# A cross-attention kernel whose PSUM scores become 11 minus the score, with the bound moved behind the exponential

## The edit

TensorE's scores now arrive in PSUM as 11 minus the score: both halves of `M` are scaled with the opposite sign, and 11 is added to row 0, column 0 of every head. Before, a tile went Exp (ScalarE), bound to both sides in place (VectorE), rounding to `p_hi` (ScalarE), subtraction to `p_lo` (VectorE). After, it goes Relu (ScalarE), Exp of the negated value in place (ScalarE), bound below with rounding to `p_hi` (VectorE), and bound with subtraction to `p_lo` (VectorE). All probabilities carry the factor exp(-11), which the softmax divides out. On ScalarE the second instruction still runs one step after the first; on VectorE both now run two steps after the scores, at the place where only the subtraction ran. TensorE's reuse of a score buffer waits for the Relu instead of the Exp.

```diff
-                    nc.vector.tensor_scalar(heads(1), eight(score_ps[1]), HEAD_DIM ** -0.5, None,
+                    nc.vector.tensor_scalar(heads(1), eight(score_ps[1]), -HEAD_DIM ** -0.5, None,
                                             ALU.mult).then_inc(m_dve, 1)
...
+                    dve.wait_ge(m_act, 1)
+                    nc.vector.tensor_scalar(M[0:1, :, 0:1], M[0:1, :, 0:1], CLIP, None, ALU.add).then_inc(m_dve, 1)
...
-                    nc.scalar.mul(heads(0), eight(score_ps[0]), HEAD_DIM ** -0.5).then_inc(m_act, 1)
+                    nc.scalar.mul(heads(0), eight(score_ps[0]), -HEAD_DIM ** -0.5).then_inc(m_act, 1)
...
-                def high_p(T, parity, i):
+                def exponential(T, parity, i):
                     m = rows(i % TILES)
-                    act.wait_ge(clipped, T + 1)
-                    if since(T, since_buffer(i) - 1):
-                        act.wait_ge(pv_done, T - since_buffer(i) + 1)
-                    nc.scalar.copy(p_hi[i % P_BUFFERS][0:m, :], e_buffer(parity, i)[0:m, :]).then_inc(p_hi_ready, 1)
+                    act.wait_ge(relu_ready, T + 1)
+                    e = e_buffer(parity, i)[0:m, :]
+                    nc.scalar.activation(e, e, ACT.Exp, scale=-1.0).then_inc(exp_ready, 1)
...
-                            nc.scalar.activation(e_buffer(it.parity, i)[0:m, :], score_ps[i % 2][0:m, :], ACT.Exp).then_inc(exp_ready, 1)
+                            nc.scalar.activation(e_buffer(it.parity, i)[0:m, :], score_ps[i % 2][0:m, :], ACT.Relu).then_inc(relu_ready, 1)
...
-                            high_p(T - 1, it.parity, i - 1)
+                            exponential(T - 1, it.parity, i - 1)
...
-                def low_p(T, parity, i):
+                def split_p(T, parity, i):
+
                     m, k = rows(i % TILES), i % P_BUFFERS
+                    e = e_buffer(parity, i)[0:m, :]
+                    dve.wait_ge(exp_ready, T + 1)
+                    if since(T, since_buffer(i) - 1):
+                        dve.wait_ge(pv_done, T - since_buffer(i) + 1)
+                    nc.vector.tensor_scalar(p_hi[k][0:m, :], e, float(np.exp(-2 * CLIP)), None, ALU.max).then_inc(p_hi_ready, 1)
                     dve.wait_ge(p_hi_ready, T + 1)
-                    nc.vector.tensor_tensor(p_lo[k][0:m, :], e_buffer(parity, i)[0:m, :], p_hi[k][0:m, :].bitcast(f32),
-                                            ALU.subtract).then_inc(p_lo_ready, 1)
+                    nc.vector.scalar_tensor_tensor(p_lo[k][0:m, :], e, float(np.exp(-2 * CLIP)), p_hi[k][0:m, :].bitcast(f32),
+                                                   ALU.max, ALU.subtract).then_inc(p_lo_ready, 1)
...
                         if it.tiles and i >= 2:
-                            low_p(p * STEPS + i - 2, it.parity, i - 2)
+                            split_p(p * STEPS + i - 2, it.parity, i - 2)
                         side(it, i)
-                        if it.tiles:
-                            T, m = p * STEPS + i, rows(i % TILES)
-                            dve.wait_ge(exp_ready, T + 1)
-                            e = e_buffer(it.parity, i)[0:m, :]
-                            nc.vector.tensor_scalar(e, e, float(np.exp(-CLIP)), float(np.exp(CLIP)), ALU.max, ALU.min).then_inc(clipped, 1)
...
-                        pe.wait_ge(exp_ready, T - 1)
+                        pe.wait_ge(relu_ready, T - 1)
```

More of the change, by code:

```diff
@@ L511, in perceiver_kernel @@
         exp_ready = sem("exp_ready")
-        clipped = sem("clipped")
+        relu_ready = sem("relu_ready")
         p_hi_ready = sem("p_hi_ready")
@@ L824, in iteration @@
                         if it.tiles and i >= 1:
-                            high_p(T - 1, it.parity, i - 1)
+                            exponential(T - 1, it.parity, i - 1)
                         if it.front and i == 0:
-                            high_p(r * STEPS + (STEPS - 1), 1 - it.parity, STEPS - 1)
+                            exponential(r * STEPS + (STEPS - 1), 1 - it.parity, STEPS - 1)
                 run(act, iteration)
@@ L1001, in iteration @@
                         if it.front and i < 2:
-                            low_p(r * STEPS + STEPS - 2 + i, 1 - it.parity, STEPS - 2 + i)
+                            split_p(r * STEPS + STEPS - 2 + i, 1 - it.parity, STEPS - 2 + i)
                         if it.tiles and i >= 2:
-                            low_p(p * STEPS + i - 2, it.parity, i - 2)
+                            split_p(p * STEPS + i - 2, it.parity, i - 2)
                         side(it, i)
-                        if it.tiles:
-                            T, m = p * STEPS + i, rows(i % TILES)
-                            dve.wait_ge(exp_ready, T + 1)
-                            e = e_buffer(it.parity, i)[0:m, :]
-                            nc.vector.tensor_scalar(e, e, float(np.exp(-CLIP)), float(np.exp(CLIP)), ALU.max, ALU.min).then_inc(clipped, 1)
                         if it.front and i == LAG - 1:
```

## The computation

```python
# x: (32, 64, 128), ctx_1024: (32, 1601, 128); H = 16 heads, D = 64
q = (lat @ Wq)                      # 32 x 16 x 64 x 64
k, v = split(ctx @ Wkv)             # 32 x 16 x 1601 x 64
attn = einsum('bhnd,bhsd->bhns', q, k) * D ** (-0.5)
attn = clip(attn, -11.0, 11.0)
attn = softmax(attn)
out = einsum('bhns,bhsd->bhnd', attn, v) @ Wo + bo
x = x + out
x = x + self_attention(layernorm(x))
x = x + experts(layernorm(x))
```

## Baseline

| what | value |
|---|---|
| median of 3 runs | 1717.04 us (1716.42 to 1718.44) |
| span of the profiled execution | 1714.9 us |
| mean granted TensorE clock | 0.969 |
| TensorE matmul busy | 1591.0 us (93%) |
| VectorE busy | 1389.8 us (81%) |
| ScalarE busy | 1102.4 us (64%) |
| GpSimd busy | 958.5 us (56%) |
| chain that ended last | PE 56%, DVE 16%, POOL 14%, issue 10%, ACT 3% |

### One profiled run, no edit

One profiled execution on the slowest core, in us unless ns is written; L12 is line 12 of the kernel. 1 busy time (PEld: TensorE's weight loads), 2 busy tenths in 40 slices (PEclk: granted clock), 3 DMA queues, 4 the chain that ended last, 5 costly groups with the idle time before them and its releaser, 6 DMA issues.

```text
span 1714.9 us, 25376 instructions
## 1 busy us (share of the span) xinstructions
PE 1591.0 (93%) x7924; PEld 1290.5 (75%) x7924; DVE 1389.8 (81%) x2525; ACT 1102.4 (64%) x1396; POOL 958.5 (56%) x779
## 2 busy tenths in 40 slices
PE   7899999998999989899998999989899998999974
PEld 6677787787877778787787877868787787877853
DVE  6888888888888878888788888878888888887742
ACT  4666666676666766666676666767666676667631
POOL 5455755566664565655556664565656556673222
PEclk9999999999999999999999999999999999999985
DMA  3010101001110001011001111000111001000000
GB/s 152 20 35 33 35 33 36 2 34 37 33 37 32 15 25 34 36 33 37 12 24 36 34 36 34 15 23 34 37 33 37 19 16 35 34 15 13 16 15 2
DMA packets 21423, 52.26 MB, mean 30 GB/s; under 512 B 4329, under 2 KB 12690, under 8 KB 20882
## 3 DMA queue, kind: packets, MB, share of 16 engines
q1 hardware_dynamic: 21266, 50.32, 8.7%
HBM read 49.00 MB, written 1.18 MB: 29 GB/s over the span
## 4 chain that ended last, share of the span: by engine, by line
PE 56%; DVE 16%; POOL 14%; issue 10%; ACT 3%; DVEq 0%; ACTq 0%; POOLq 0%
PE out_ps L1025 20%; PE score_ps L1025 20%; POOL ctx L273 8%; DVE p_lo L836 7%; PE bank_a L1121 4%; POOL rstd L267 2%; PE bank_a L1190 2%; PE bank_b L1077 2%; POOL att L694 2%; POOL att L669 2%; DVE expo L1010 1%; DVE xt_lo L855 1%; PE bank_b L1110 1%; PE bank_a L1182 1%; PE bank_b L1182 1%
## 5 line engine op out<-in xcount | busy, mean ns | idle before, releaser
L836 DVE TENSOR_TENSOR p_lo<-expo,p_hi 128x1024 fp32r<-128x1024 f32 (+1 forms) x416 | 607.0, 1459 | 35.8 <-ACT p_hi L733 25.1
L819 ACT ACTIVATE expo<-score_ps 128x1024 f32<-128x1024 f32 (+1 forms) x416 | 427.3, 1027 | 247.9 <-PE score_ps L1025 246.5
L733 ACT CAST p_hi<-expo 128x1024 fp32r<-128x1024 f32 (+1 forms) x416 | 433.8, 1043 | 107.0 <-DVE expo L1010 96.6
L1010 DVE TENSOR_SCALAR expo<-expo 128x1024 f32<-128x1024 f32 (+1 forms) x416 | 360.0, 865 | 144.3 <-ACT expo L819 144.3
L273 POOL TENSOR_SCALAR ctx<-ctx,neg_mean,rstd 128x127 f32<-128x127 f32 (+1 forms) x416 | 334.1, 820 | 3.9
L1025 PE MATMUL score_ps<-q_hi,xt_hi 128*128 128x512 f32 (+1 forms) x832 | 297.6, 439 | 39.8 <-DVE q_lo L888 39.8
L1025 PE MATMUL out_ps<-p_hi,xh_hi 128*128 128x512 f32 (+1 forms) x832 | 270.5, 407 | 30.0 <-DVE p_lo L836 26.9
L1025 PE MATMUL out_ps<-p_lo,xh_hi 128*128 128x512 f32 (+1 forms) x832 | 264.1, 399 | 0.0
L1025 PE MATMUL score_ps<-q_hi,xt_lo 128*128 128x512 f32 (+1 forms) x832 | 263.1, 398 | 0.0
L1025 PE MATMUL score_ps<-q_lo,xt_hi 128*128 128x512 f32 (+1 forms) x832 | 262.9, 398 | 0.0
L1025 PE MATMUL out_ps<-p_hi,xh_lo 128*128 128x512 f32 (+1 forms) x832 | 261.8, 396 | 0.0
(11 more groups left out here) (181 smaller groups left out, 1906.4 us busy)
## 6 DMA issues: line engine op xcount, KB each, us to landing
ctx<-in_ctx SPq DMA_DIRECT2D x32, 768.0 KB
shared<-recip_row SPq DMA_DIRECT2D x32, 512.0 KB, 3.5
kept_sb<-in_kept SPq DMA_DIRECT2D x1, 1412.0 KB
once_sb<-in_once SPq DMA_DIRECT2D x1, 1161.0 KB, 8.1
project_sb<-in_project SPq DMA_DIRECT2D x1, 1090.0 KB, 5.3
ctx<-in_ctx SPq DMA_DIRECT2D x32, 32.5 KB
xq<-in_x SPq DMA_DIRECT2D x16, 64.0 KB, 3.8
res<-in_x SPq DMA_DIRECT2D x16, 64.0 KB, 3.6
```

The source lines that it names most:

```text
L733: nc.scalar.copy(p_hi[i % P_BUFFERS][0:m, :], e_buffer(parity, i)[0:m, :]).then_inc(p_hi_ready, 1)
L819: nc.scalar.activation(e_buffer(it.parity, i)[0:m, :], score_ps[i % 2][0:m, :], ACT.Exp).then_inc(exp_ready, 1)
L836: nc.vector.tensor_tensor(p_lo[k][0:m, :], e_buffer(parity, i)[0:m, :], p_hi[k][0:m, :].bitcast(f32), ALU.subtract).then_inc(p_lo_ready, 1)
L1010: nc.vector.tensor_scalar(e, e, float(np.exp(-CLIP)), float(np.exp(CLIP)), ALU.max, ALU.min).then_inc(clipped, 1)
```

## A guess before measuring

Per pair, TensorE paces about 54 us, then VectorE is full, then TensorE waits on a VectorE-GpSimd chain. 0.7 + 0.75 us less slack, about 1 us, times 15 pairs gives 15 us: 1732 us, range 1702 to 1758.

## On the chip

Run time went up by 2.9%.

The changed kernel takes 1765.97 us (median of 4 runs, 1764.78 to 1770.8) against 1716.73 us for the kernel before: ratio 1.0292, 95% interval 1.0277 to 1.0307. That is slower by 49 us, more than three times the 15 us that the prediction gave, and outside its range.

The account below looks back on a forecast made before the run.

Parts of the forecast that it names:

- The instructions stay as dear as they were: All element-wise work, four instructions per 128x1024 tile: amount unchanged, bound 883 ns moved, p_lo keeps 1457 ns with one more operation.
- In the stretch in which VectorE is fullest, from the last wait to the statistics, one instruction more: 0.7 us: Full stretch, VectorE busy 21.08 of 22.00 us: one more VectorE instruction before the statistics, 0.7 us later per pair.
- At the end of the pair, p_hi ahead of p_lo and att_sum: 0.75 us: Chain p_lo, att_sum, GpSimd, transpose that TensorE waits for: p_hi now stands ahead, 0.75 us later per pair.
- For about 54 us of each pair TensorE paces the kernel, so nothing is lost there: First stretch of each pair, about 54 us: TensorE sets the pace; the sum has no term for it.
- ScalarE no longer waits for VectorE; that gives nothing: ScalarE's waits for VectorE's bound disappear, but they do not hold TensorE, so the gain is put at nothing.
- The way to the other side, VectorE running ahead through its side work to the statistics 1.5 us sooner: VectorE, no longer waiting for the current tile's exponential, gains 1.5 us per pair; time near 1695 us; faster given 0.28.

## Looking back

### Why the prediction had the sign right and the size wrong

The main cause of the slowdown is order, not work. The change put the bound with its rounding (p_hi) behind VectorE's waits for ScalarE and directly ahead of p_lo, and the exponential that both need behind the Relu of the next tile on ScalarE. With the same instructions in another order, p_hi at the end of the step before and each exponential behind its own Relu, the kernel took 1710.93 us, against 1765.97 us for the change and 1716.73 us before it. Moving p_hi alone gave 1739.1 us, moving the exponential alone 1747.72 us. The forecast summed to about 1 us per pair of batch entries; the mean of 13 pairs grew by 3.41 us.

- *The instructions stay as dear as they were.* Right of the operations, not of the mean time that the forecast kept for p_lo: it rose from 1457 to 1556 ns, and VectorE's busy time by 71.5 us. But with p_lo as a plain subtraction the kernel took 1764.78 us and p_lo 1557 ns. The means follow the place: in the order that ends at 1710.93 us p_lo averages 1627 ns. The Relu cost no table load either: ScalarE loads its table 14 times at the tiles' exponentials after the change as before it, 1283 ns each. The Trainium skill, "ScalarE: Activation LUTs", section "Table sets: the hidden batching unit", says that cheap functions such as relu are in every set; the trace agrees, with those 14 loads.
- *In the stretch in which VectorE is fullest, from the last wait to the statistics, one instruction more: 0.7 us.* The direction was right, the term too small. From ScalarE's copy of out_ps to var_eps, the end of the context statistics, a pair took 22.96 us before and 25.17 after (means of 13 pairs), 2.21 us more. Putting p_hi ahead of the instructions that wait for ScalarE takes 1.24 us of it back, with either order of ScalarE. The other 0.97 us stays in both. There GpSimd's xh_lo now holds up p_lo, which takes 4.64 us, where before it held up the bound behind p_lo for 3.65 us: p_lo and the next bound take 5.81 us together instead of 4.86. The prediction did not have this meeting of the two engines in its sum.
- *At the end of the pair, p_hi ahead of p_lo and att_sum: 0.75 us.* Right for the piece, in the pair looked at: from the start of q_lo, the VectorE instruction ahead of p_hi, to att_sum, the sum of the self-attention's softmax, it takes 2.47 us where it took 1.74. But the stretch around it, from var_eps to the transposes of the self-attention's weights (att), did not grow: 21.42 us after and 22.07 before in the mean. In the pair looked at it became 1.76 us shorter, since GpSimd's part did: 8 normalising instructions and the subtraction ahead of the softmax's exponential took 8.27 us on the chain instead of 9.76, and its division of att up to the transposes 1.43 instead of 2.50. The prediction had not seen that gain, and no run separates why these GpSimd instructions take less.
- *For about 54 us of each pair TensorE paces the kernel, so nothing is lost there.* This is the step that failed: a term put at nothing. From the transposes of att to the next pair's queries a pair took 41.51 us before and 43.22 after (means of 13), 1.71 us more, and TensorE's idle time in it went from 0.11 to 0.96 us. The 1.03 us of the Relu that ScalarE now does ahead of the exponential had been overlooked; the prediction had counted only a bound's 0.7 us on VectorE. Moving only the exponential ahead of the next tile's Relu brings the stretch to 41.92 us and the kernel to 1747.72 us. This term and the 1.51 us by which the full stretch was counted too low are the main shares of the miss. VectorE had little slack to take up the delay: behind the later p_lo the chain ran through VectorE and ScalarE for over 30 us of this stretch, and before the change VectorE had been busy for 27.59 us in 31.48 us of it, in this row (us, then busy us of TensorE, its weight loads, VectorE, ScalarE and GpSimd):

```profile
946.43:977.91 31.48, 31.48 (x179) 26.84 (x178) 27.59 (x64) 21.89 (x29) 20.05 (x16) 1.00 0.13 44
```

- *ScalarE no longer waits for VectorE; that gives nothing.* Right in the order that the change has. Those 96.6 us of waits were gone, and VectorE's own waits for the exponential fell from 144.3 to 88.2 us, but no gain of TensorE from it can be seen in the stretch that it paces, which became longer.
- *The way to the other side, VectorE running ahead through its side work to the statistics 1.5 us sooner.* It did not come about: 80 of the 416 p_hi waited for their exponential, and the statistics came 2.21 us later. Once both instructions were moved, the kernel did become faster than before, by 0.36%, but not in this way: the statistics still came 0.96 us later, and the gain stood behind them, where the stretch to the transposes of att took 20.88 us instead of 22.07.

What stays open: how much of the cost is the wait of p_lo for the end of p_hi. Added alone to the kernel before, such a wait cost about 1 us in all: it made the full stretch 1.21 us longer and the one behind it 1.22 us shorter. In the changed kernel's order it was not tried by itself. Why the stretch behind the statistics became shorter in these runs is open too.

### What to carry to other kernels

Where engines run in program order, moving an instruction to the consuming engine and behind a later release can cost even when the work and its kinds stay the same, here 49 us: count, for each stretch, how many instructions stand between the last release and the result, on the producing engine too. An engine that is busy for 27.59 of 31.48 us is no spare engine, although another one is the chain there. When one engine makes a value and then uses it, put the making ahead of that engine's waits for others, and let its input be made as early as its buffers allow; the two together brought back 55 us here.

### What the runs showed of the hardware

On VectorE an instruction that waits for the end of its neighbour starts 0.04 us after it, where one that does not wait starts 0.08 us before the recorded end: 0.12 us later in all. With such a wait added to each step, the kernel before took 0.13% longer. The Trainium skill, "VectorE: DVE Perf Modes", section "The DRAIN you can't avoid", reports from a run of eight copies that a semaphore after each costs nothing extra; a wait on it did cost those 0.12 us here, and the measurement decides.

VectorE's bound, 0.69 us undisturbed, took 3.22 us while GpSimd's xh_lo ran. Timeline of the changed kernel:

```profile
976.03 3.78 POOL L644 TENSOR_TENSOR xh_lo<-ctx,xh_hi 128x1664 fp32r<-128x1664 f32 x1 [3.62 <-DVE xh_hi L870]
...
977.14 3.22 DVE L841 TENSOR_SCALAR p_hi<-expo 128x1024 fp32r<-128x1024 f32 x1
```

It ends 0.55 us after GpSimd's instruction does. The Trainium skill, "SBUF — State Buffer", section "Who interferes with whom", says that the two engines share a port pair and that, where both need it, the loser is blocked until the other's instruction ends; the trace agrees with these rows.

Before the change p_lo met this xh_lo and took 3.42 us, so here the loss only changed its victim. The other xh_lo of each pair lies in the full stretch, and there the change made the loss larger. Timeline of the kernel before, with the bound (L1010):

```profile
1006.14 5.65 POOL L642 TENSOR_TENSOR xh_lo<-ctx,xh_hi 128x1664 fp32r<-128x1664 f32 x1 [6.02 <-DVE xh_hi L863]
...
1006.97 1.21 DVE L836 TENSOR_TENSOR p_lo<-expo,p_hi 128x1024 fp32r<-128x1024 f32 x1
...
1008.69 3.65 DVE L1010 TENSOR_SCALAR expo<-expo 128x1024 f32<-128x1024 f32 x1
```

The same place in the changed kernel:

```profile
933.21 4.50 POOL L644 TENSOR_TENSOR xh_lo<-ctx,xh_hi 128x1664 fp32r<-128x1664 f32 x1 [6.88 <-DVE xh_hi L870]
...
934.15 4.64 DVE L843 SCALAR_TENSOR_TENSOR p_lo<-expo,p_hi 128x1024 fp32r<-128x1024 f32 x1
```

Before, p_lo starts 0.07 us ahead of the recorded end of the bound in front of it and passes in 1.21 us; the next bound is held, and xh_lo takes 5.65 us. After, p_lo starts 0.04 us behind the end of p_hi, is held for 4.64 us, and xh_lo takes 4.50. It is so in each of 14 pairs of either trace. (The recorded start of xh_lo is not yet the moment from which it holds VectorE: behind it, in both kernels, one more bound or p_hi passes in 0.66 us.) The kernel before with nothing but the added wait turns to 4.64 and 4.50 us in all 14 as well, so that wait is enough to decide which of the two VectorE instructions is held.
